# The last own value projection moved behind the key transposes, and the last norm and first two experts cut into two halves of 256 tokens

## The chip, the cores and the metric

The kernel runs on 1 core of one Trainium2 chip. The metric is device time of one execution in microseconds (us): the median of several runs. A single profiled execution stands beside them. Durations in the text come from its trace.

Engines are named as in the profile: PE is TensorE (PEld its weight loads), DVE is VectorE, ACT is ScalarE, POOL is GpSimd, SP is SyncE, whose queue issues every DMA here.

## The reference, cut to what matters

Two layers over 512 tokens (2 batches of 256) of width 512. Layer 0 is a quantised product with the context and a feed-forward net with 4-bit weights. Layer 1 is cross attention (32 query heads, 8 key/value heads, keys from 512 context rows and the 256 own rows of a batch) and a mixture of 16 experts with 2 chosen, plus a shared net. The change is in layer 1.

```python
kv = jnp.concatenate([context, latents], axis=1)
q = rms_norm(latents @ Wq);  k = rms_norm(kv @ Wk);  v = kv @ Wv
probs = softmax(q @ k.T / sqrt(128));  out = (probs @ v) @ Wo
...
x = x + _L1_xattn_ref(_layernorm(x, axis=-1), ctx_4096, ...)
x = x + _L1_ffn_ref(_layernorm(x, axis=-1), ...)
# ffn: logits = x2 @ gate_w.T -> softmax -> top 2
#      each expert: silu(x2 @ g.T) * (x2 @ u.T) @ d.T, summed with the router's weights
```

## The kernel before, in words

Five engine programs are written out by hand and meet only in semaphores; nothing reorders them. Precise products are made from 16-bit halves: every operand is split into a high part (`_hi`, a copy by ACT) and a remainder (`_lo`, a subtraction by DVE, or by POOL for the probabilities), and `product` runs three matmuls for each block of 128 (`PARTS`).

**The own rows.** After the feed-forward net of layer 0, a loop over four tiles `t` of 128 tokens (`z = CT + t`) projects keys (`project_keys`, 24 matmuls of 512 columns) and values (`project_values`, 24 matmuls, into PSUM banks `GATE`, `UP`), normalises the keys (`key_rms`, `norm_keys`) and transposes them (`transpose_keys`, 8). In the last tile the queries of group 0 are mixed in: `project_queries` (12 matmuls for a head), `sum_squares` (8 matmuls of one column for a head), evictions by `query_out` on ACT (three activations; the second may not overwrite `q_sq_hi` before `sum_squares` of the head before has read it) and `query_lo` on DVE. `wq_part(1, ..)` and `wq_lo(1, ..)` split the query weights of group 1.

**The attention.** For each of 8 groups there are 16 steps `n`: `score` (3 matmuls of 512 and 3 of 256 columns), `row_maximum` and `negate_maximum` on DVE, the exponential on ACT, `probs_high` on ACT, the remainder on POOL, a DMA transpose on SP. Attending (`attend`) comes 8 to 10 steps behind, the output projection (`project_out`) 12 to 15, and `add_attention` on DVE 13 to 16 behind. `due` says what falls in a step. `next_queries` makes the queries of the next group in one bank, `Q_BANK`. After the last group a tail of 13 steps drains the pipeline, with `project_out` going through two banks in turn.

**The last norm and the experts.** In the tail DVE weaves the layer norm of the first two token tiles (`front`) between additions; `back` does the last two when all is added. PE transposes the result (`transpose_ln`), ACT and DVE split it (`ln_lo`), and the experts follow: `expert_in` (24 matmuls: 12 for the gate, 12 for the up part), `route` (the router), `expert_out` (12), and on DVE `expert_lo` (remainder of weights), the product of gate and up, and `add_expert`. Expert 0 and 1 are written ahead of the loop.

## Time and profile before

| | |
|---|---|
| median of 3 runs (range) | 964.33 us (963.97 to 965.97) |
| the profiled execution, its own time | 961.18 us |
| its span, first to last instruction | 959.0 us |
| mean granted TensorE clock | 0.990 of full |
| busy: PE, DVE, ACT, POOL | 887.4, 764.8, 636.8, 220.2 us |

The clock is given as a share of 2.4 GHz; 0.50 is the lower level, 1.2 GHz. A busy engine is not one that sets the time: in each stage it must be read which wait ends last. The idle time that a row prints in square brackets is that of its engine just before the row, with what ended it.

### The profile page before, as it was taken

What the parts mean: (1) busy time and instruction counts of PE and PEld (TensorE: products, weight loads), DVE (VectorE), ACT (ScalarE), POOL (GpSimd) and SP (SyncE); (2) the same over time, 40 slices, a digit from 0 to 9 for tenths busy, and PEclk for the clock granted to TensorE, in tenths of its full rate; (3) what the DMA queues carried; (4) which work ended last, traced back from release to release, by engine and by line L of the source; (5) the groups of instructions that cost most, each with busy time, mean ns of one, the idle gap of its engine ahead of it and who ended that gap; (6) DMA issues with size and microseconds to landing.
All of it is one profiled execution on the core that took longest, in us unless ns stands there. A gap on an engine that the chain in (4) does not pass through costs nothing.

```text
span 959.0 us, 14228 instructions
## 1 busy us (share of the span) xinstructions
PE 887.4 (93%) x4248; PEld 422.0 (44%) x4248; DVE 764.8 (80%) x1366; ACT 636.8 (66%) x936; POOL 220.2 (23%) x147
## 2 busy tenths in 40 slices
PE   2898999999999878999999999999999879999998
PEld 1443444444454434444544444454544334444443
DVE  7999999999585567888788788878778876777776
ACT  6766989897276578777787777877777815333331
POOL 0000000000000035545445454454545500000000
PEclk9999999999999979999999999999999998999999
DMA  8532343342110039886877677678669762233301
GB/s 328 172 94 84 114 132 101 101 126 66 44 66 1 0 76 188 137 165 140 175 156 157 126 166 157 127 162 162 127 131 184 150 180 66 99 100 113 111 4 44
DMA packets 222212, 115.86 MB, mean 121 GB/s; under 512 B 203232, under 2 KB 203232, under 8 KB 222176
## 3 DMA queue, kind: packets, MB, share of 16 engines
q1 hardware_dynamic: 222176, 115.41, 51.0%
q8 instruction: 19, 0.31, 0.1%
q14 instruction: 17, 0.14, 0.0%
HBM read 64.01 MB, written 1.05 MB: 68 GB/s over the span
## 4 chain that ended last, share of the span: by engine, by line
issue 58%; POOL 21%; PE 17%; DVE 2%; ACT 1%; DMA 1%; POOLq 0%; SPq 0%; DVEq 0%; ACTq 0%
POOL arena L437 21%; PE psum L751 17%; ACT arena L443 1%; DMA arena<-wo 1%; DVE arena L1434 0%; DVE arena L1525 0%; POOLq L436 0%; DVE arena L1156 0%; SPq L372 0%; ACT arena L684 0%; DVE arena L1367 0%; DVE row_max L1407 0%; DVE bn L1139 0%; DVE arena L1426 0%; DVE arena L1534 0%
## 5 line engine op out<-in xcount | busy, mean ns | idle before, releaser
L751 PE MATMUL psum<-arena 128*128 128x512 f16 x2640 | 601.2, 381 | 31.9 <-DVE arena L1361 8.9
L751 PEld LDWEIGHTS psum<-arena 128*128 128x128 f16 (+1 forms) x2640 | 254.8, 98 | 345.3 <-issue 48.5
L437 POOL TENSOR_TENSOR arena<-arena 128x768 f16<-128x768 f32 x128 | 218.7, 1709 | 549.3 <-ACT arena L443 549.3
L443 ACT ACTIVATE arena<-arena 128x768 f16<-128x768 f32 (+2 forms) x220 | 193.4, 898 | 100.7 <-DVE arena L1531 72.5
L684 ACT ACTIVATE arena<-psum,neg_max,rq_now 128x768 f32<-128x768 f32 x128 | 126.9, 991 | 83.0 <-DVE neg_max L1416 81.4
L1407 DVE TENSOR_REDUCE row_max<-psum 128x1 f32<-128x768 f32 x128 | 122.1, 954 | 50.4 <-PE psum L976 49.5
L1187 DVE SCALAR_TENSOR_TENSOR arena<-arena 128x768 f32<-128x768 f32 x168 | 148.4, 952 | 2.3 <-ACT arena L504 2.2
L975 PE MATMUL psum<-arena 128*128 (+1 forms) x384 | 133.4, 383 | 1.3 <-ACT arena L684 1.1
L504 ACT ACTIVATE arena<-arena,curve_b 128x1536 f32<-128x1536 int32 (+1 forms) x84 | 127.8, 1566 | 5.2 <-DVE arena L1187 4.4
L443 ACT ACTIVATE arena<-psum 128x512 f16<-128x512 f32 (+3 forms) x126 | 72.6, 585 | 73.6 <-PE psum L751 62.5
L976 PE MATMUL psum<-arena 128*128 (+1 forms) x384 | 105.5, 275 | 0.0
L809 PE MATMUL psum<-arena 128*128 128x512 f32 x224 | 98.5, 593 | 2.6 <-DVE arena L1187 2.6
L1434 DVE SCALAR_TENSOR_TENSOR arena<-psum,inv_sum,arena 128x512 f32<-128x512 f32 x128 | 95.4, 745 | 4.6 <-PE psum L751 2.6
L809 PEld LDWEIGHTS psum<-arena 128*128 128x128 f32 x224 | 42.5, 190 | 56.2 <-issue 51.9
L1439 DVE SCALAR_TENSOR_TENSOR arena<-arena 128x1536 f16<-128x1536 f32 x20 | 35.1, 1757 | 35.2 <-ACT arena L443 35.2
L975 PEld LDWEIGHTS psum<-arena 128*128 (+1 forms) x384 | 37.6, 98 | 45.6 <-ACT arena L684 3.5
L1525 DVE SCALAR_TENSOR_TENSOR arena<-psum,combine,arena 128x512 f32<-128x512 f32 x80 | 54.3, 744 | 0.0
L816 PE MATMUL psum<-arena 128*128 128x512 f32 x112 | 51.0, 598 | 1.3 <-DVE arena L1274 1.3
L976 PEld LDWEIGHTS psum<-arena 128*128 (+1 forms) x384 | 37.7, 98 | 14.2
L1416 DVE TENSOR_SCALAR neg_max<-row_max,rq_now 128x1 f32<-128x1 f32 x128 | 27.4, 214 | 6.4 <-DVE rq_v L1382 1.2
L1367 DVE SCALAR_TENSOR_TENSOR arena<-arena 128x1024 f16<-128x1024 f32 x16 | 20.2, 1260 | 15.1 <-ACT arena L443 15.1
L816 PEld LDWEIGHTS psum<-arena 128*128 128x128 f32 x112 | 20.7, 190 | 24.3 <-issue 20.1
(125 smaller groups left out, 550.5 us busy)
## 6 DMA issues: line engine op xcount, KB each, us to landing
arena<-experts SPq DMA_DIRECT2D x20, 768.0 KB, 4.4
arena<-codes SPq DMA_DIRECT2D x14, 768.0 KB, 6.1
arena<-absmax SPq DMA_DIRECT2D x28, 384.0 KB, 5.0
arena<-wq SPq DMA_DIRECT2D x8, 1024.0 KB, 6.2
arena<-wo SPq DMA_DIRECT2D x16, 512.0 KB, 4.5
arena<-ctx_t SPq DMA_DIRECT2D x2, 1024.0 KB, 10.7
arena<-wv SPq DMA_DIRECT2D x2, 1024.0 KB, 12.8
arena<-ctx SPq DMA_DIRECT2D x2, 1024.0 KB, 15.0
```

What stands on the lines that cost most here:

```text
L437: pool.tensor_tensor(lo, probs[n % 2], hi, ALU.subtract).then_inc(probs_split, 1)
L443: nc.scalar.activation(o, i, ACT.Copy, scale=scale).then_inc(done, 1)
L504: nc.scalar.activation(target[name], source[name], ACT.Abs if name == "bend" else ACT.Square, scale=CURVES[name][0], bias=curve_b[:, f:f + ...
L684: nc.scalar.activation(probs[n % 2], SCORE[n % 2], ACT.Exp, scale=rq_now[:, h * TT + s:h * TT + s + 1], bias=neg_max[:, n % 4:n % 4 + 1], ...
L751: m = nc.tensor.matmul(o, lhs(a, k), rhs(b, k), start=first and n == 0, stop=last and n == total - 1)
L809: m = nc.tensor.matmul(o, w0[b][:, c + k * P:c + (k + 1) * P], xnT32[:, k, :], start=k == 0, stop=k == KD - 1)
L816: m = nc.tensor.matmul(DOWN[t], h0[b][:, t * P:(t + 1) * P], w0[b][:, 2 * D:3 * D], start=first, stop=True, skip_group_check=True)
L975: nc.tensor.matmul(o[:, 0:CTX], q, key_head(KTc[kb], g, b * CTX, CTX), start=p == 0, stop=p == parts - 1)
L976: m = nc.tensor.matmul(o[:, CTX:KEYS], q, key_head(KTl[kb], g, b * (KEYS - CTX), KEYS - CTX), start=p == 0, stop=p == parts - 1)
L1187: vec.scalar_tensor_tensor(o[:, r], in0[:, r], scalar, in1[:, r], op0, op1).then_inc(terms_combined, 1)
L1407: return step.did(vec.tensor_reduce(row_max[:, c], SCORE[n % 2], AX, ALU.max))
L1434: vec.scalar_tensor_tensor(x_res[:, s, :], PROJ[h % 2], inv_sum[:, c:c + 1], x_res[:, s, :], ALU.mult, ALU.add)\
```

## The change

It has two parts, in different places of the program.

At the end of the own rows, `project_values` of the last tile (with its evictions by ACT and DVE) no longer stands in the loop; it comes after the transposes of the last keys. The split of group 1's query weights on DVE, which stood behind the first maximum of the attention, now stands ahead of it, and the last value remainders with it. `sum_squares` of heads 0, 1 and 2 move; that of head 2 now stands behind the value projection. The last keys are transposed into `KV0`, `KV1`.

At the end of the attention, the last four output projections get banks of their own (`TAIL_BANKS`), the norm of the first 256 tokens is made earlier by DVE, its transposes are evicted apart, the remainder is made by POOL, and the gate and up products of experts 0 and 1 are made in two halves of 256 columns each. The weights of expert 1 are loaded at step 10 of the last group, not after step 15, and split at the start of the tail.

```diff
-        KEY_BANKS = (... (KV0, KV1), (GATE, UP))
+        KEY_BANKS = (... (KV0, KV1), (KV0, KV1))
+        TAIL_BANKS = (bank[5], bank[4], bank[6], bank[7])
+        EARLY, LATE = slice(0, TOK // 2), slice(TOK // 2, TOK)
# SP
-                    if n == STEPS - 1 and last:
+                    if n == 10 and last:
                         load_expert(1, 1)
# POOL, behind its attention loop
+            for k in range(KD):
+                pool.wait_ge(early_copied, k + 1)
+                pool.wait_ge(early_hi, k + 1)
+                pool.tensor_tensor(xnT[1][:, k, EARLY], early32[:, k, :], xnT[0][:, k, EARLY], ALU.subtract).then_inc(early_lo, 1)
# ACT, own rows
-                values_hi(z, own_values(0, t), (GATE, UP))
+                else:
+                    values_hi(z, own_values(0, t), (GATE, UP))
...
             wq_part(1, 0)
             wq_part(1, 1)
+            values_hi(z, own_values(0, TT - 1), (GATE, UP))
# ACT, tail
+            expert_hi(1, 1)
             for n in range(STEPS, LAST):
                 ...
-            expert_hi(1, 1)
+            for k in range(KD):
+                act.wait_ge(early_transposed, k + 1)
+                copy(early32[:, k, :], LN_BANK2[k][:, EARLY], 1.0, early_copied)
+                copy(xnT[0][:, k, EARLY], LN_BANK2[k][:, EARLY], 1.0, early_hi)
             for k in range(KD):
                 act.wait_ge(ln_transposed, 2 * KD + k + 1)
-                copy(xnT[0][:, k, :], LN_BANK2[k], 1.0, ln_hi)
+                copy(xnT[0][:, k, LATE], LN_BANK2[k][:, LATE], 1.0, ln_hi)
# PE, own rows, last tile
-                    sum_squares(0, 0)
-                project_values(z, own_rows(t), (GATE, UP))
-                if t == TT - 1:
-                    sum_squares(0, 1)
+                if t < TT - 1:
+                    project_values(z, own_rows(t), (GATE, UP))
                 transpose_keys(z - 1, KEY_BANKS[t + 1], (z - 1) % 2)
+            sum_squares(0, 0)
             for h in range(2, GROUP):
                 queries_read(h - 1)
                 project_queries(h, Q0_BANK[h])
+                if h == 2:
+                    sum_squares(0, 1)
+            transpose_keys(z, KEY_BANKS[TT + 1], z % 2)
+            project_values(z, own_rows(TT - 1), (GATE, UP))
             sum_squares(0, 2)
-            transpose_keys(z, KEY_BANKS[TT + 1], z % 2)
# PE, project_out
-                wait_past(pe, attn_added, GROUP * S + h - 1)
+                tail = isinstance(S, int) and S == KVH * TT - 1
+                if not tail or h >= 2:
+                    wait_past(pe, attn_added, GROUP * S + h - (3 if tail else 1))
+                o = TAIL_BANKS[h] if tail else PROJ[h % 2]
# PE, behind the tail
-            transpose_ln(LN_BANK2, 3 * TT, early=2, of=xn_last)
-            expert_in(0, 0)
-            route()
-            expert_in(1, 1)
+            def expert_in_half(e, tokens, done=(None, None), wait_for=lambda k: None):
+                for j in range(2):
+                    product(bank[4 + 2 * e + j][:, tokens], lambda a, k: e_w[e][a][:, k * 2 * P + j * P:k * 2 * P + (j + 1) * P],
+                            lambda b, k: xnT[b][:, k, tokens], range(KD), done[j], wait_for=wait_for if j == 0 else lambda k: None)
+            transpose_ln(LN_BANK2, 3 * TT, range(2), xn_last, early_transposed)
+            pe.wait_ge(attn_added, STEPS * KVH - 2)
+            early_expert(0)
+            pe.wait_ge(early_hi, KD)
+            transpose_ln(LN_BANK2, 3 * TT, range(2, TT), xn_last)
+            pe.wait_ge(attn_added, STEPS * KVH)
+            early_expert(1)
+            expert_in_half(0, LATE, (e_gate_done, e_up_done), late_split)
+            route()
+            expert_in_half(1, LATE, (e_gate_done, e_up_done))
# DVE
             keys_lo(z, key_tile(0, z), key_tile(1, z), KEY_BANKS[TT + 1])
+            wq_lo(1, 0)
+            wq_lo(1, 1)
+            values_lo(z, own_values(0, TT - 1), own_values(1, TT - 1), (GATE, UP))
...
-                    if first and n == 0:
-                        wq_lo(1, 0)
-                        wq_lo(1, 1)
...
-                if n > STEPS + 4:
-                    for _ in range(3):
+                if n in (STEPS + 4, STEPS + 5):
+                    for _ in range(6):
                         next(front, None)
-                if n == LAST - 2:
+                if n == STEPS + 6:
                     run(front)
+                if n == STEPS + 1:
+                    expert_lo(1, 1)
+                if n == LAST - 5:
                     dve.wait_ge(attn_added, STEPS * KVH - GROUP)
                     next(back)
             run(back)
-            ln_lo(2 + KD, LN_BANK2)
-            expert_lo(1, 1)
+            ln_lo(2 + KD, LN_BANK2, LATE)
```

(`early_expert(e)` waits for the expert's weights and calls `expert_in_half(e, EARLY, wait_for=early_split)`, which waits for ACT's and POOL's block k.)

Three places show what moved. The first is PE at the end of the own rows. Before, behind the transposes of the third tile's keys, come the queries of heads 2 and 3 (12 matmuls each), the squares of head 2 and the transposes of the last keys:

```order
L829 MATMUL psum<-ident,arena 128x128 [waits k_normed,k_copied]
L829 MATMUL psum<-ident,arena 128x128 x7
L751 MATMUL psum<-arena 128x512 [waits q_split,q_squared,q_hi]
L751 MATMUL psum<-arena 128x512 x11
...
L913 MATMUL psum<-ones_hi,q_sq_hi 128x1 [waits sumsq_read,sq_split,q_squared]
...
L829 MATMUL psum<-ident,arena 128x128 [waits k_normed,v_split,v_hi]
```

Now, from the queries of head 3 on, PE has this:

```order
L759 MATMUL psum<-arena 128x512 [waits q_split,q_squared,q_hi]
L759 MATMUL psum<-arena 128x512 x11
L837 MATMUL psum<-ident,arena 128x128 [waits k_normed,k_split,k_hi]
L837 MATMUL psum<-ident,arena 128x128 x7
L759 MATMUL psum<-arena 128x512 [waits v_split,v_hi]
L759 MATMUL psum<-arena 128x512 x23
L921 MATMUL psum<-ones_hi,q_sq_hi 128x1 [waits sumsq_read,sq_split,q_squared]
```

The 24 matmuls of the last values, which stood ahead of the first rows shown of before, are now behind the last transposes, and the squares of head 2 behind them.

The second place is DVE at the start of the attention, from the remainders of the last keys to the reciprocal root of the next heads. Before:

```order
L1289 SCALAR_TENSOR_TENSOR arena<-psum,w_qk,arena 128x4x128 [waits k_hi] x2
L1407 TENSOR_REDUCE row_max<-psum 128x1 [waits scores_ready]
L1382 TENSOR_SCALAR rq_v<-psum 128x8 [waits q_sumsq]
L1416 TENSOR_SCALAR neg_max<-row_max,rq_now 128x1 [waits dve_step,rq_ready,sumsq_read]
L1361 SCALAR_TENSOR_TENSOR arena<-arena 128x1024 [waits wq_hi] x2
L1110 TENSOR_SCALAR rq_next<-rq_v 128x8
```

and now:

```order
L1323 SCALAR_TENSOR_TENSOR arena<-psum,w_qk,arena 128x4x128 [waits k_hi] x2
L1395 SCALAR_TENSOR_TENSOR arena<-arena 128x1024 [waits wq_hi] x2
L1233 SCALAR_TENSOR_TENSOR arena<-psum,arena 128x512 [waits v_hi] x2
L1445 TENSOR_REDUCE row_max<-psum 128x1 [waits scores_ready]
L1416 TENSOR_SCALAR rq_v<-psum 128x8 [waits q_sumsq]
L1454 TENSOR_SCALAR neg_max<-row_max,rq_now 128x1 [waits dve_step,rq_ready,sumsq_read]
L1144 TENSOR_SCALAR rq_next<-rq_v 128x8
```

The two weight remainders and the two value remainders stand ahead of the first row maximum; nothing large is left between it and the second.

The third place is PE behind the last output projections, before (transposes of the first two token tiles, of the last two, then expert 0):

```order
L736 MATMUL psum<-ident,arena 128x128 [waits x_normed,probs_ready]
L736 MATMUL psum<-ident,arena 128x128 x7
L741 MATMUL psum<-ident,arena 128x128 [waits x_normed]
L741 MATMUL psum<-ident,arena 128x128 x7
L751 MATMUL psum<-arena 128x512 [waits ln_hi,ln_ready,ew_split,ew_hi]
```

and now:

```order
L749 MATMUL psum<-ident,arena 128x128 [waits x_normed,probs_ready]
L749 MATMUL psum<-ident,arena 128x128 x7
L759 MATMUL psum<-arena 128x256 [waits early_hi,ew_split,early_lo,ew_hi,attn_added]
...
L759 MATMUL psum<-arena 128x256 x14
L749 MATMUL psum<-ident,arena 128x128 [waits x_normed,early_hi]
L749 MATMUL psum<-ident,arena 128x128 x7
L759 MATMUL psum<-arena 128x256 [waits early_hi,ew_split,early_lo,ew_hi,attn_added]
```

24 matmuls of 256 columns (expert 0, first tokens) now stand between the two sets of transposes, and 24 more of expert 1 behind the second.

## Rows read from the trace of the kernel before

**Rows 1.** Stretches of the span: busy time of each engine, clock, DMA.

```profile
400.00:500.00 100.00, 95.92 (x542) 47.67 (x540) 81.18 (x150) 76.33 (x124) 49.05 (x30) 1.00 0.80 156
```

**Rows 2.** Timeline of PE, 318 to 358 us: start, length, instructions, idle before.

```profile
319.84 5.34 PE L751 MATMUL psum<-arena 128*128 128x512 f16 x24
...
333.16 0.16 PE L913 MATMUL psum<-ones_hi,q_sq_hi 128*128 128x1 bf16 x1 [1.68 <-issue]
...
337.36 0.16 PE L913 MATMUL psum<-ones_hi,q_sq_hi 128*128 128x1 bf16 x1 [2.93 <-DVE arena L1289]
...
342.27 4.66 PE L751 MATMUL psum<-arena 128*128 128x512 f16 x12 [0.70 <-DVE arena L1361]
...
352.74 0.27 PE L976 MATMUL psum<-arena 128*128 128x256 f16 x1
352.85 0.38 PE L975 MATMUL psum<-arena 128*128 128x512 f16 x1
```

**Rows 3.** Timeline of ACT, 318 to 358 us.

```profile
333.53 0.60 ACT L620 ACTIVATE q_sq_hi<-psum 128x512 bf16<-128x512 f32 x1 [1.43 <-PE psum L914]
...
341.03 0.99 ACT L684 ACTIVATE arena<-psum,neg_max,rq_now 128x768 f32<-128x768 f32 x1 [2.07 <-DVE neg_max L1416]
...
346.74 0.99 ACT L684 ACTIVATE arena<-psum,neg_max,rq_now 128x768 f32<-128x768 f32 x1 [3.75 <-DVE neg_max L1416]
...
350.04 1.00 ACT L684 ACTIVATE arena<-psum,neg_max,rq_now 128x768 f32<-128x768 f32 x1
```

**Rows 4.** Timeline of DVE, 318 to 358 us.

```profile
325.85 0.69 DVE L1199 SCALAR_TENSOR_TENSOR arena<-psum,arena 128x512 f16<-128x512 f32 x1 [1.90 <-ACT arena L443]
328.75 1.41 DVE L1289 SCALAR_TENSOR_TENSOR arena<-psum,w_qk,arena 128x512 f16<-128x512 f32 x2 [2.21 <-ACT arena L536]
...
335.86 1.40 DVE L1289 SCALAR_TENSOR_TENSOR arena<-psum,w_qk,arena 128x512 f16<-128x512 f32 x2
339.69 0.96 DVE L1407 TENSOR_REDUCE row_max<-psum 128x1 f32<-128x768 f32 x1 [2.43 <-PE psum L976]
...
340.91 2.35 DVE L1361 SCALAR_TENSOR_TENSOR arena<-arena 128x1024 f16<-128x1024 f32 x2
343.18 1.61 DVE L1110 TENSOR_SCALAR rq_next<-rq_v 128x8 int32<-128x8 int32 x1
```

**Rows 5.** Timeline of POOL, from 342 us.

```profile
343.07 1.69 POOL L437 TENSOR_TENSOR arena<-arena 128x768 f16<-128x768 f32 x1 [340.93 <-ACT arena L443]
```

**Rows 6.** Timeline of PE, 762 to 825 us.

```profile
786.34 1.04 PE L736 MATMUL psum<-ident,arena 128*128 128x128 f32 x8
791.59 1.97 PE L741 MATMUL psum<-ident,arena 128*128 128x128 f32 x8 [4.21 <-DVE arena L1156]
793.78 6.78 PE L751 MATMUL psum<-arena 128*128 128x512 f16 x24 [0.22 <-DVE arena L1353]
```

**Rows 7.** Timeline of DVE, 755 to 825 us.

```profile
777.04 1.27 DVE L1139 BATCH_NORM_STATS2 bn<-arena 128x6 f32<-128x512 f32 x2
...
787.80 0.69 DVE L1139 BATCH_NORM_STATS2 bn<-arena 128x6 f32<-128x512 f32 x1
...
790.53 1.00 DVE L1156 TENSOR_SCALAR arena<-arena,mv,ln_r 128x512 f32<-128x512 f32 x2
...
800.67 0.69 DVE L1531 SCALAR_TENSOR_TENSOR arena<-psum,arena 128x512 f32<-128x512 f32 x1 [3.58 <-PE psum L751]
...
809.69 0.69 DVE L1531 SCALAR_TENSOR_TENSOR arena<-psum,arena 128x512 f32<-128x512 f32 x1 [0.22 <-issue]
```

**Rows 8.** Timeline of ACT, 755 to 825 us.

```profile
758.79 1.06 ACT L443 ACTIVATE arena<-arena 128x1024 f16<-128x1024 f32 x1 [2.08 <-DMA arena<-wo]
...
792.31 2.06 ACT L443 ACTIVATE arena<-psum 128x512 f16<-128x512 f32 x4 [10.80 <-PE psum L741]
```

**Rows 9.** Timeline of PE, 808 to 850 us.

```profile
840.04 10.15 PE L751 MATMUL psum<-arena 128*128 128x512 f16 x46 [1.90 <-DVE arena L1525]
```

**Rows 10.** The loads of expert weights, from SP's issue to landing (line L376).

```profile
DMA to landing us min/median/max: 4.0/4.4/8.7
```

More of the change, by code:

```diff
@@ L730, in _, with transpose_ln @@
         def _(pe):
[L731 to L733 removed]
+            def transpose_ln(banks, normed, tiles=range(TT), of=xn, done=ln_transposed):
+                pe.wait_ge(x_normed, normed + tiles[-1] + 1)
                 for k in range(KD):
[L735 to L740 removed]
+                    for t in tiles:
                         m = nc.tensor.transpose(banks[k][:, t * P:(t + 1) * P], of[:, t, k * P:(k + 1) * P], ident[:, :])
[L742 removed]
+                    m.then_inc(done, 1)
             def product(o, lhs, rhs, ks, done=None, first=True, last=True, wait_for=lambda k: None):
```

55 lines of the change are left out of this document (30 added, 25 removed).

## The prediction

> **What bounds the kernel now.** I first read the stretches: between 400 and 500 us PE is busy 95.92 of 100 us at the full clock [rows 1]. Nothing in the body of the attention is touched by the change, so it can only win or lose where PE idles, at the two seams. The timelines of PE show them. At the start of the attention PE idles 1.68 us before the squares of head 2, 2.93 us before the first score, and 0.70 us before the queries of group 1 [rows 2]; ACT, which makes the exponentials, waits 2.07 us for its first and 3.75 us for its second [rows 3]. At the end PE idles 4.21 us before the transposes of the last two token tiles [rows 6]. The clock follows: 24 matmuls that take 5.34 us in one place [rows 2] take 6.78 us behind that pause [rows 6], and 12 take 4.66 us at 342.27 [rows 2], where the half rate would make 12 x 0.43 = 5.2 us and the full rate 2.6.
>
> The profiled execution took 961.18 us with a span of 959.0 us; the median of the runs is 964.33 us, 3.15 above it. I make the sum on the trace and take it off the median. A measurement of this kernel tells about 0.2% (1.9 us) from no change.
>
> **First seam, up to the first exponential.** PE has the same work, in another order. A matmul of 512 columns costs 5.34 / 24, about 0.216 us from start to start [rows 2]. The 24 of the last values no longer start at 319.84. So the queries of head 2 run 319.84 to 322.4 (12 x 0.216), the squares of head 1 need 0.2, the queries of head 3 end at 325.3. The transposes of the last keys wait until DVE has read the third tile's keys out of the same banks; that pair of remainders stood at 328.75 [rows 4], behind ACT's eviction of the second value half, whose remainder is at 325.85 [rows 4]. With the values gone that chain no longer waits for their 5.2 us of matmuls, only for ACT's squares of head 1; I take 4.7 us off, so the pair ends near 325.5. Transposes to 326.4, values 24 x 0.216 = 5.2 to 331.65, squares of head 2 to 331.85. Behind these squares ACT is queued: it may not overwrite `q_sq_hi` for head 3 before. That wait is new in its place and is priced here: ACT's row at 333.53 [rows 3] moves to 332.0, 1.5 us earlier. From there to the first score the chain is the same (two activations, the last keys on ACT, their remainders on DVE, 335.86 [rows 4]; 337.36 - 333.53 = 3.8 us [rows 2, 3]): PE starts the score at 335.85 instead of 337.36.
>
> DVE then no longer goes straight to the first row maximum. It makes two weight remainders, 2.35 us [rows 4], and two value remainders, 2 x 0.69 less overlap = 1.25 [rows 4]: 335.7 + 3.6 = 339.3. The maximum stood at 339.69 [rows 4]. So the first exponential gains only 0.4 to 0.5 us, 341.03 to 340.55 [rows 3].
>
> **First seam, second exponential.** Before, between the first and the second maximum lay the 2.35 us and a tiny operation (L1110) of 1.61 us [rows 4], which lies beside POOL's first subtraction, 343.07 and 1.69 long [rows 5]. Both leave the stretch: what remains is a maximum of 0.96 [rows 4] and six operations of about 0.2, and POOL starts no earlier than 342.5. The second exponential comes 2.05 us behind the first, at 342.6, where it stood at 346.74 [rows 3]: 4.1 us. The third is ACT's own (the first step's copy and the three activations of a query), 350.04 - 346.74 = 3.3 us behind the second [rows 3], if the queries of group 1 are projected by 344.5. They wait for the last value remainder (339.3) and, at half rate, would end at 339.65 + 12 x 0.43 = 344.8; at full rate 342.2. So the 4.1 us pass into the attention, where everything follows relative to that. Cover gone: the values' evictions on ACT (2 of 0.6 us) now end at 337.2, with the table load behind them at 338.5, 2 us ahead of need. **Term: 4.1 us**; ends 1.5 (only the earlier score) and 4.6.
>
> **Second seam, up to the norm.** In the tail DVE does the first half's norm in larger pieces, starting at 775.6 instead of 777.04 [rows 7], pays 1.76 for expert 1's weights where it idled, and ends the first half's norm at 781.2, before the last out remainder. It therefore reaches the last four additions at 783.7; with four banks they follow each other every 0.66 us to 786.45. The last statistics start at 786.5 instead of 787.80 [rows 7]: 1.3 us. The chain from them to PE's transposes is 791.59 - 787.80 = 3.8 us [rows 6, 7], giving 790.3.
>
> **Something new stands beside it.** ACT evicts 256 columns twice for each of 4 blocks. Four of 512 take 2.06 us [rows 8], 0.49 apart; for 256 I take 0.36 (between half of it and all of it), eight are 2.8 us, from 785.05 to 787.9. POOL subtracts 256 columns; 768 cost 1.69 [rows 5]; I take 0.6 each, bounds 0.56 (in proportion) and 1.69. Its last ends at 788.5. PE's early half of expert 0 ends at 788.6 + 0.3 + 12 x 0.11 = 790.3. A matmul of 256 columns is 0.11 from start to start (352.74 to 352.85 [rows 2]); a chain of such alone has no row, so its ends are 0.11 and, as for 512 columns, 0.216.
>
> POOL's work lies from 785.9 to 788.5, and DVE's eleven small norm steps from 787.1 to 789.2. The row of L1110 says what that costs: 1.61 us beside POOL's 1.69 [rows 4, 5]. Two POOL operations of 0.6 are left, each may hold one step: +0.9 us, ends 0 and 1.3. The late transposes start at 791.15.
>
> The Trainium skill (SBUF — State Buffer, section "SBUF: two separate sides") says that VectorE and GpSimd share a pair of ports as an exclusive lock held for a whole instruction, against VectorE operations with two SBUF inputs or in a two-port mode. By it the root's steps are blocked as in L1110's row; without it the sum would be 0.9 us better, so row and rule both go into the 0.9.
>
> **Second seam, from the transposes on.** Transposes 8 x 0.13 = 1.04 [rows 6], expert 1's early half 24 x 0.108 = 2.6, which covers ACT's and DVE's splitting of the late half (done 2 us after the transposes start), expert 0's late half 2.6. Its up part is read 0.3 us after: 791.15 + 1.0 + 2.6 + 2.6 + 0.3 = 797.6. That product stood at 800.67 [rows 7]: **term 3.1 us.** It decides: from it the router and the next DVE product at 809.69 [rows 7], and DVE runs on without waiting for PE until PE waits for DVE's addition at 840.04, 1.90 us [rows 9]. PE itself gains more (half of expert 1 is done), and stands waiting: for `logits_read`, 5.3 us behind the product, about 1.5 us of the saved time. Ends of this term: -2.1 (each 256-column matmul on the path, 48 of them, costs 0.216) and 4.0 (no blocking).
>
> **The load of expert 1** enters SP's queue between the transposes of steps 10 and 11, three instructions behind the last `wo` load, for which ACT already waits 2.08 us [rows 8]. It lands in 4.0 to 8.7 us [rows 10], before ACT wants it at 768. I cost it at nothing, since it is issued behind the `wo` load; where transfers meet, a load is late by up to 8.7 - 4.4 = 4.3 us [rows 10], which is the other bound.
>
> **Sum.** 4.1 + 3.1 = 7.2 us: 961.18 to 954.0 for a profiled execution, 964.33 - 7.2 = **957.1 us** as median.
>
> **Rivals.**
> - *The clock drops between the halves.* After the early transposes PE gets three matmuls at a time, 0.33 busy in 0.7, for about 3 us. Against it: after a first pause of 1.1 us the pauses are of 0.4, where 4.21 us stood in one piece [rows 6]. For it: pauses of 1.68 and 2.93 us around only 1.3 us of work were enough to find the 12 matmuls at 342.27 slow [rows 2]. Cost 1.0 to 1.7 us: 958.3. Chance 0.22.
> - *The first seam gives only the 1.5 us of the earlier score*, because the third exponential waits for `Q_BANK`'s queries or DVE for POOL: 959.7. Against it the 2.35 us that leave DVE. Chance 0.10.
> - *POOL is the new bound*: a short subtraction costs as a long one, 4 x 1.69 = 6.8 us; expert 0's early half ends at 794.2, the late transposes behind it, the second term goes to 0: 960.2. Chance 0.08.
> - *The `wo` load lands later*, by about half of that bound, 2.1 us: 959.2. Chance 0.08.
> - *Slower*: PE stays at half rate into the attention. It now idles 4.0 us in one piece (331.85 to 335.85) ahead of the first score, where it had 1.68 and 2.93, and before its rate came back only about 9 us after it restarted, with 12 matmuls in 4.66 us on the way [rows 2]. Each us of attention at half rate costs 0.96 us [rows 1]; with 7.2 gained, it is slower by over 0.2% from 9.5 us of half-rate attention on, 966.2 at that point. Against it: PE has work with hardly a gap from 335.85 to beyond 342. Chance 0.03.
> - The main case has 0.46; 0.03 is left for more (no blocking, 956.2 and below).
>
> **Numbers.** The range reaches from 955.3 (both upper ends, 4.6 + 4.0, and a little noise) to 960.4 (the POOL case). The main case's own range is 956.0 to 958.2. Faster by over 0.2%: all but the slower case and half of the cases in which two losses meet, 0.93; within: 0.04; slower: 0.03.
>
> **What the profile of the changed kernel would show.** The squares of head 2 near 331.7; the first score near 335.9; exponentials near 340.6, 342.6 and 345.9. At the end, times less 4.1: last statistics 1.3 us earlier, a norm chain stretched by one or two long small operations, 256-column matmuls 0.11 apart, the first expert product 3.1 us earlier, a PE pause before `expert_out(0)`, and again a pause at the fourth expert. I am wrong if the third exponential waits for something other than ACT, if the clock row is 0.50 after 786 us, or if PE waits for POOL long after its transposes.

## The result, and the profile after

The changed kernel takes 955.97 us (median of 5 runs, 954.40 to 958.58), the kernel before on the same chip 963.97 (5 runs, 962.80 to 965.97): ratio 0.9916, 95% interval 0.9897 to 0.9936, that is 8.0 us less. Predicted were 957.1 and 7.2 less. The profiled execution of the changed kernel took 957.05 us, its span is 955.3, its mean clock 0.995.

The two traces can't be laid over each other as they are. The first row is before, the second after, PE near 82 us, in code that the change does not touch (columns as in [rows 2]):

```profile
81.84 7.13 PE L809 MATMUL psum<-arena 128*128 128x512 f32 x16 [2.65 <-DVE arena L1187]
```
```profile
81.99 8.83 PE L817 MATMUL psum<-arena 128*128 128x512 f32 x16 [2.64 <-DVE arena L1221]
```

Behind the same pause the same 16 matmuls take 1.70 us longer. So I read each seam against a fixed point ahead of it: for the first seam ACT's copy of the second query, for the second ACT's copy of the outputs of the tile before the last. In the kernel before they are

```profile
318.72 0.60 ACT L443 ACTIVATE arena<-psum 128x512 f16<-128x512 f32 x1 [1.01 <-PE psum L751]
...
772.75 0.60 ACT L443 ACTIVATE arena<-psum 128x512 f16<-128x512 f32 x1 [4.36 <-PE psum L751]
```

**First seam.** ACT after; the first row is the fixed point (1.82 later than before), the others answer to [rows 3]:

```profile
320.54 0.60 ACT L452 ACTIVATE arena<-psum 128x512 f16<-128x512 f32 x1 [1.02 <-PE psum L759]
...
333.82 0.60 ACT L629 ACTIVATE q_sq_hi<-psum 128x512 bf16<-128x512 f32 x1 [5.49 <-PE psum L922]
...
342.26 0.99 ACT L694 ACTIVATE arena<-psum,neg_max,rq_now 128x768 f32<-128x768 f32 x1 [2.04 <-DVE neg_max L1454]
...
344.26 0.99 ACT L694 ACTIVATE arena<-psum,neg_max,rq_now 128x768 f32<-128x768 f32 x1
...
347.56 1.00 ACT L694 ACTIVATE arena<-psum,neg_max,rq_now 128x768 f32<-128x768 f32 x1
...
353.96 0.99 ACT L694 ACTIVATE arena<-psum,neg_max,rq_now 128x768 f32<-128x768 f32 x1 [1.85 <-DVE neg_max L1454]
```

Less the 1.82, the first three exponentials come 0.59, 4.30 and 4.30 us earlier than in [rows 3]; the wait of 3.75 us is gone. The fifth (the last row) comes only 2.80 earlier than its row of before, which is shown below. DVE shows the first part (it answers to [rows 4]): the weight and value remainders now stand ahead of the first maximum, and no operation of over 0.3 us is left between the first maximum and the second at 343.03. The operation that is held beside POOL has not gone: it is the last row here, beside POOL's subtraction of 344.30 to 345.94. But it now stands behind the second maximum, and the third exponential waits for ACT's own work and not for it.

```profile
336.14 1.40 DVE L1323 SCALAR_TENSOR_TENSOR arena<-psum,w_qk,arena 128x512 f16<-128x512 f32 x2
337.46 2.35 DVE L1395 SCALAR_TENSOR_TENSOR arena<-arena 128x1024 f16<-128x1024 f32 x2
339.73 1.28 DVE L1233 SCALAR_TENSOR_TENSOR arena<-psum,arena 128x512 f16<-128x512 f32 x2
340.93 0.94 DVE L1445 TENSOR_REDUCE row_max<-psum 128x1 f32<-128x768 f32 x1
...
344.34 1.63 DVE L1157 SCALAR_TENSOR_TENSOR rq_t<-rq_t 128x8 f32<-128x8 f32 x1
```

PE and the stretches (columns as in [rows 1]; the clock is the third number from the end) show the second part:

```profile
337.65 0.16 PE L921 MATMUL psum<-ones_hi,q_sq_hi 128*128 128x1 bf16 x1 [3.87 <-DVE arena L1323]
...
348.55 2.72 PE L759 MATMUL psum<-arena 128*128 128x512 f16 x6 [2.00 <-DVE arena L1409]
```
```profile
336.00:342.00 6.00, 4.35 (x23) 2.28 (x24) 5.95 (x9) 4.21 (x6) 0.00 (x0) 0.72 0.00 0
...
348.00:354.00 6.00, 5.45 (x28) 2.58 (x29) 3.25 (x6) 3.46 (x7) 3.28 (x2) 0.72 0.86 159
```

PE's work for the first score (the squares of head 3, then the score) starts 1.53 earlier, less the 1.82. Behind it the clock is at its lower level for part of the stretch, as before. It falls once more in 348 to 354: the six matmuls behind a pause of 2.00 us take 2.72 us. In the kernel before, the same six, and the fifth exponential behind them, are

```profile
351.03 1.46 PE L751 MATMUL psum<-arena 128*128 128x512 f16 x6 [2.00 <-DVE arena L1375]
```
```profile
354.94 0.99 ACT L684 ACTIVATE arena<-psum,neg_max,rq_now 128x768 f32<-128x768 f32 x1 [0.35 <-DVE neg_max L1416]
```

That is where the fifth exponential lost 1.5 us.

**Second seam.** DVE, POOL, ACT and PE after, answering to [rows 5 to 8]:

```profile
783.19 3.38 DVE L1473 SCALAR_TENSOR_TENSOR arena<-psum,inv_sum,arena 128x512 f32<-128x512 f32 x4
786.61 0.69 DVE L1173 BATCH_NORM_STATS2 bn<-arena 128x6 f32<-128x512 f32 x1
...
787.55 0.17 DVE L1180 TENSOR_SCALAR ln_v<-mv 128x2 f32<-128x2 f32 x1
...
796.89 0.69 DVE L1569 SCALAR_TENSOR_TENSOR arena<-psum,arena 128x512 f32<-128x512 f32 x1 [4.13 <-PE psum L759]
```
```profile
784.95 2.56 POOL L446 TENSOR_TENSOR arena<-arena 128x256 f16<-128x256 f32 x4 [15.55 <-ACT arena L452]
```
```profile
772.03 0.60 ACT L452 ACTIVATE arena<-psum 128x512 f16<-128x512 f32 x1 [2.98 <-PE psum L759]
...
784.14 2.32 ACT L452 ACTIVATE arena<-psum 128x256 f32<-128x256 f32 x8 [4.71 <-PE psum L749]
```
```profile
785.76 3.69 PE L759 MATMUL psum<-arena 128*128 128x256 f16 x24 [1.00 <-DVE arena L1473]
790.48 1.06 PE L749 MATMUL psum<-ident,arena 128*128 128x128 f32 x8 [1.03 <-DVE arena L1190]
791.38 5.40 PE L759 MATMUL psum<-arena 128*128 128x256 f16 x48
```

The first expert product (796.89) stands 24.86 us behind the fixed point (772.03), before 27.92 (800.67 - 772.75): 3.06 us. PE's two pauses are of 1.0 us where one of 4.21 stood, and its clock is 1.00 in all of 774 to 804. From the product to the end of the span it is 158.41 us, before 158.33. PE's pause for the router's logits is 1.59 us, that at the fourth expert 1.89 (1.90 in [rows 9]), ACT's wait for `wo` 2.12 (2.08 in [rows 8]).

### The profile page after: what moved, and what is told of

Its sections match the earlier page's. It is cut to its first block, busy times and chain, and to the rows that moved or that the text cites. A ratio compares the mean times of both kernels' runs of the same rounds, so it can differ in the third digit from the quotient of the medians.

```text
span 955.3 us, 14349 instructions
## 1 busy us (share of the span) xinstructions
PE 887.7 (93%) x4296; PEld 426.2 (45%) x4296; DVE 763.7 (80%) x1366; ACT 638.3 (67%) x944; POOL 222.8 (23%) x151
## 4 chain that ended last, share of the span: by engine, by line
issue 59%; POOL 21%; PE 13%; DVE 4%; ACT 1%; DMA 1%; POOLq 0%; SPq 0%; DVEq 0%; ACTq 0%
POOL arena L441 21%; PE psum L759 13%; DVE arena L1563 1%; ACT arena L452 1%; DVE arena L1473 1%; DMA arena<-wo 1%; POOLq L440 0%; DVE arena L1478 0%; DVE arena L1569 0%; DVE arena L1572 0%; DVE bn L1173 0%; DVE arena L1190 0%; SPq L376 0%; ACT arena L694 0%; ACT L721 0%
## 5 line engine op out<-in xcount | busy, mean ns | idle before, releaser
L759 PE MATMUL psum<-arena 128*128 128x512 f16 (+1 forms) x2688 | 601.2, 376 | 32.1 <-DVE arena L1395 8.4
L759 PEld LDWEIGHTS psum<-arena 128*128 128x128 f16 (+1 forms) x2688 | 258.8, 98 | 340.3 <-issue 45.3
L452 ACT ACTIVATE arena<-psum 128x512 f16<-128x512 f32 (+5 forms) x134 | 74.1, 570 | 67.7 <-PE psum L759 58.2
L817 PEld LDWEIGHTS psum<-arena 128*128 128x128 f32 x224 | 43.1, 193 | 57.4 <-issue 53.0
L1409 DVE SCALAR_TENSOR_TENSOR arena<-psum,arena 128x512 f32 (+1 forms) x32 | 22.0, 686 | 12.9 <-ACT arena L630 11.8
```

The source lines that it names most:

```text
L452: nc.scalar.activation(o, i, ACT.Copy, scale=scale).then_inc(done, 1)
L759: m = nc.tensor.matmul(o, lhs(a, k), rhs(b, k), start=first and n == 0, stop=last and n == total - 1)
L817: m = nc.tensor.matmul(o, w0[b][:, c + k * P:c + (k + 1) * P], xnT32[:, k, :], start=k == 0, stop=k == KD - 1)
```

## The experiments

Ratios are against the kernel before on the same chip. In this table each profiled execution is cut at the fixed points: from the first to the second (first seam and attention), from there to the first expert product (second seam), and from that to the end.

| kernel | to the 2nd point | second seam | rest | time, us | ratio (95%) |
|---|---|---|---|---|---|
| before | 454.03 | 27.92 | 158.33 | 963.97 | 1 |
| changed | 451.49 | 24.86 | 158.41 | 955.97 | 0.9916 (0.9897 to 0.9936) |
| first seam alone | 451.56 | 28.13 | 158.37 | 959.13 | 0.9956 (0.9942 to 0.9971) |
| second seam alone | 454.00 | 24.87 | 158.37 | 958.93 | 0.9954 (0.9940 to 0.9967) |
| weights behind the maximum | 455.66 | 24.87 | 158.45 | 959.73, one run | |
| experts at full width | 450.88 | 27.77 | 158.40 | 957.56, one run | |
| full width, 15 matmuls in the pause | 451.18 | 27.02 | 158.33 | 959.15, one run | |
| full width, pause covered | 452.21 | 25.67 | 158.36 | 956.83, one run | |
| POOL beside the norm | 452.21 | 28.25 | 158.45 | 961.47, one run | |
| squares between the value halves | 447.70 | 24.87 | 158.39 | 953.12 | 0.9868 (0.9850 to 0.9887) |
| the same, second time | 449.46 | 24.86 | 158.40 | 953.75 | 0.9900 (0.9879 to 0.9921) |
| the same, pauses filled | 449.30 | 24.85 | 158.35 | 954.46 | 0.9885 (0.9868 to 0.9903) |
| squares between, one block ahead | 449.24 | 23.64 | 158.35 | 952.36 | 0.9886 (0.9860 to 0.9911) |

The rest agrees within 0.12 us in all of them. The second seam repeats within 0.02 us where it is the changed one; as it was before it reads 27.92 and 28.13. The attention's stretch varies more: six kernels with the same first seam read 450.88, 451.18, 451.49, 451.56, 452.21 and 452.21. Against 454.03 and 454.00 with the first seam as before, that is 1.8 to 3.2 us less, and not the 4.30 us by which the second exponential comes earlier. PE has two pauses of 1.7 to 2.0 us at the start of the attention, four steps apart. In each of these six executions the clock falls behind one of the two; in both executions with the first seam as before it holds behind both. Whether the new order brings the fall with it is not shown.

**The first seam alone** (the changed kernel with everything behind the attention as before).

```diff
-            early_expert(0)            # and what belongs to the halves, the early norm,
-            early_expert(1)            # TAIL_BANKS and the earlier load of expert 1
+            expert_in(0, 0)
+            route()
+            expert_in(1, 1)
```

> Only the first part of the change: last value projection behind the key transposes, split of group 1's query weights ahead of the first maximum. Theory: the two seams are independent and this one is worth 4.3 us by the trace (from ACT's copy of the second query to the second exponential 28.0 us before, 23.7 expected), less 1.5 us in executions in which the clock falls after the 2 us pause at step 3: the median 3 to 4.5 us below before. Rival: the first seam gives only the 1.5 us of the earlier score, and the rest of the measured 8 us comes from the second seam: 1 to 2 us below before.

Measured: 4.2 us less (2.8 to 5.6). The first three exponentials stand 21.73, 23.73 and 27.02 us behind the fixed point, before 22.31, 28.02 and 31.32: the last two 4.3 earlier. The fifth keeps this, but the ninth comes 3.64 us behind the eighth, where it was 2.38 before (362.67 and 365.05). The clock falls here too, only at the second of the two pauses:

```profile
358.39 1.77 PE L753 MATMUL psum<-arena 128*128 128x512 f16 x6 [2.00 <-DVE arena L1383]
```
```profile
363.64 0.99 ACT L686 ACTIVATE arena<-psum,neg_max,rq_now 128x768 f32<-128x768 f32 x1 [1.69 <-DVE neg_max L1428]
```

So this execution reaches the second fixed point only 2.47 us earlier than before, less than the 4.2 of the runs; the runs without a trace don't show where the rest lies. The second seam is 28.13, as long as before within 0.21.

**The second seam alone** (the own rows and DVE's order at the start of the attention as before).

```diff
-                else:
-                    values_hi(z, own_values(0, t), (GATE, UP))
+                values_hi(z, own_values(0, t), (GATE, UP))
...
-            project_values(z, own_rows(TT - 1), (GATE, UP))
```

> Only the second part: four banks, early half of the norm, POOL's remainder, halves of experts 0 and 1, earlier load of expert 1. Theory: 3.1 us by the trace (from ACT's out copy before the last-but-one attended tile to the first expert product 27.9 us before, 24.9 expected), so the median 2.5 to 4 us below before, and with the first part alone it adds up to the 8.0 us of the whole change within the noise of 1.5 us. Rival: most of the 8 us is here, 6 to 7 us below before.

Measured: 4.4 us less (3.2 to 5.8) in the runs, above the 2.5 to 4 expected, and 3.05 in the trace, just below that interval. The exponentials stand where they stood before. Ratios multiply to 0.9956 x 0.9954 = 0.9910, the whole has 0.9916: the parts add up.

**The weight remainders behind the first maximum again.**

```diff
-            wq_lo(1, 0)
-            wq_lo(1, 1)
             values_lo(z, own_values(0, TT - 1), own_values(1, TT - 1), (GATE, UP))
...
                     negate_maximum(g, n, m)
+                    if first and n == 0:
+                        wq_lo(1, 0)
+                        wq_lo(1, 1)
```

> The changed kernel with the two remainders of group 1's query weights put back behind the first maximum, and nothing else. Theory: the second exponential gained because these 2.35 us left the way between two maxima. Here the first exponential comes up to 2.3 us earlier than in the changed kernel (the score is ready, only the value remainders stand before the maximum), the second comes at the same place or up to 1.6 us later, since POOL's first subtraction again falls on DVE's tiny operation behind the weights. Rival: the gain came from the earlier score; then the second exponential comes 2 us earlier than in the changed kernel as well.

DVE, POOL and ACT of this kernel; the fixed point is at 319.02:

```profile
339.36 2.35 DVE L1395 SCALAR_TENSOR_TENSOR arena<-arena 128x1024 f16<-128x1024 f32 x2
341.63 1.61 DVE L1144 TENSOR_SCALAR rq_next<-rq_v 128x8 int32<-128x8 int32 x1
```
```profile
341.52 1.69 POOL L441 TENSOR_TENSOR arena<-arena 128x768 f16<-128x768 f32 x1 [339.38 <-ACT arena L452]
```
```profile
339.48 0.99 ACT L694 ACTIVATE arena<-psum,neg_max,rq_now 128x768 f32<-128x768 f32 x1 [0.78 <-DVE neg_max L1452]
...
345.19 0.99 ACT L694 ACTIVATE arena<-psum,neg_max,rq_now 128x768 f32<-128x768 f32 x1 [3.75 <-DVE neg_max L1452]
```

The first exponential comes 1.26 us earlier than in the changed kernel (20.46 behind the fixed point, not 21.72), the second 2.45 later (26.17, not 23.72; at most 1.6 later was expected), with the 3.75 us wait of [rows 3] back. From the first to the second it is 5.71 us, exactly as before (346.74 - 341.03), and 2.00 in the changed kernel. The pair that [rows 4] held, 2.35 of remainders and the operation held beside POOL, is what lay between the exponentials, and moving the remainders is what took it out.

**The experts at full width** (no half products; the early norm, the free banks and POOL's subtraction stay).

```diff
-            early_expert(0)
             pe.wait_ge(early_hi, KD)
             transpose_ln(LN_BANK2, 3 * TT, range(2, TT), xn_last)
             pe.wait_ge(attn_added, STEPS * KVH)
-            early_expert(1)
-            expert_in_half(0, LATE, (e_gate_done, e_up_done), late_split)
+            pe.wait_ge(early_lo, KD)
...
+            expert_in_half(0, slice(0, TOK), (e_gate_done, e_up_done), late_split)
             route()
-            expert_in_half(1, LATE, (e_gate_done, e_up_done))
...
+            expert_in_half(1, slice(0, TOK), (e_gate_done, e_up_done))
```

> The changed kernel with experts 0 and 1 in full width of 512 columns behind both sets of transposes; the early norm, the four banks, POOL's remainder and the earlier load stay. Theory: the halves are the larger piece of the second seam. The early half of expert 0 filled a wait, so here 24 matmuls of 512 columns (5.2 us) stand between the late transposes and the first product instead of 48 of 256 (5.2 us), but nothing covers the splitting of the late half: the product comes 0.9 to 1.5 us later than in the changed kernel, more if the clock falls in the longer pause (up to 1.7 us). Rival: the halves are what the seam is worth, and the product comes 3 us later, at the place of before.

```profile
788.08 1.94 PE L749 MATMUL psum<-ident,arena 128*128 128x128 f32 x8 [5.72 <-DVE arena L1193]
789.81 7.47 PE L759 MATMUL psum<-arena 128*128 128x512 f16 x24
```

PE waits 5.72 us in one piece, and behind it the transposes take 1.94 instead of 1.06 and the 24 matmuls 7.47 instead of 5.3: the product is 2.91 us later than in the changed kernel. That is the rival's 3 us, but also the theory's 1.5 with a fall of the clock on top, so it does not decide between them. The halves are nearly the whole second seam. But work and clock went away together here; the next two part them.

**Full width, with matmuls in the pause whose result nothing reads**, first 15:

```diff
...
+            for _ in range(15):
+                nc.tensor.matmul(bank[4], e_w[0][0][:, 0:P], e_w[0][0][:, 0:TOK], start=True, stop=True)
             pe.wait_ge(early_hi, KD)
```

> The kernel with the first two experts' input products at full width, with 15 matmuls whose result nothing reads put into PE's pause of 5.72 us before the last transposes. The outputs are computed as before. It parts two things which the halves bring together: work done during the norm, and a clock that stays up. The full-width kernel had its first expert product 2.9 us later than the changed kernel, with its 24 matmuls in 7.47 us instead of 5.3. Theory: the clock is 1.00 here behind the transposes, the 24 take 5.3 us and the transposes 1.0 instead of 1.9, so the product comes about 2.5 to 3 us earlier than at full width without these matmuls, that is within 0.5 us of the changed kernel: the gain of the halves is then mostly the clock. Rival: the gain is the 12 half-width matmuls of expert 0 done ahead; then the product stays 1.3 to 2.9 us later than in the changed kernel.

The theory's condition was not met: 2.21 us of pause were left, the transposes took 1.06 but the 24 still 7.03, and PE stood 0.37 for ACT's split. The product came 0.75 earlier than at full width alone and 2.16 later than in the changed kernel. That number is in the rival's range, but as the clock was down for the 24 it says nothing for the rival. So once more, with the pause covered:

```diff
-            for _ in range(15):
+            for _ in range(25):
...
             transpose_ln(LN_BANK2, 3 * TT, range(2, TT), xn_last)
+            for _ in range(4):
+                nc.tensor.matmul(bank[4], e_w[0][0][:, 0:P], e_w[0][0][:, 0:TOK], start=True, stop=True)
```

> The first two experts' input products at full width, with 25 matmuls whose result nothing reads ahead of the last transposes (5.4 us, as long as PE's pause) and 4 behind them. The outputs are computed as before. With 15 such matmuls a pause of 2.21 us was left, the 24 took 7.03 us and the first product came 27.02 us behind ACT's copy of the last outputs, where the changed kernel has 24.86. Theory (what the halves give the first product is the clock and nothing else: 24 matmuls of 512 columns are as long as 48 of 256): with no pause the 24 take 5.3 us and the product comes 24.9 to 25.6 us behind the copy; the 4 matmuls of 0.216 behind the transposes cover ACT's splitting and cost up to 0.4. Rival: the clock stays down in spite of the matmuls, or the splitting of the late half is what sets the product: 26.5 or more.

```profile
783.80 5.57 PE L1118 MATMUL psum<-arena 128*128 128x512 f16 x25
789.42 1.06 PE L749 MATMUL psum<-ident,arena 128*128 128x128 f32 x8
790.32 1.03 PE L1122 MATMUL psum<-arena 128*128 128x512 f16 x4
791.19 5.34 PE L759 MATMUL psum<-arena 128*128 128x512 f16 x24
```

The second seam takes 25.67 us (24.9 to 25.6 was expected), of which the four matmuls are 0.87. They stand where PE would else wait for ACT's split, 0.37 us with the 15 matmuls above. So I estimate 25.67 - 0.87 + 0.37, about 25.2, without them, where the halves have 24.86: at equal clock the halves bring the first product about 0.3 us. 48 matmuls of 256 columns are as long as 24 of 512; what they do is to fill the pause, so that the clock stays up, and to cover the split of the late half. Not run was the kernel before with nothing but such matmuls in its pause of 4.21 us, which would tell how much of the second seam needs the rest of the change.

**POOL busy beside the small norm steps** (four subtractions more, result unread).

```diff
+            for k in range(KD):
+                pool.tensor_tensor(spare[:, k, :], early32[:, k, :], xnT[0][:, k, EARLY], ALU.subtract)
```

> The whole change, with four more POOL subtractions of 128x256 (0.64 us each, result unread) behind the early ones, so that POOL is busy while DVE makes the small steps of the last norm. In the changed kernel POOL ended 0.04 us before them and nothing was held up. Theory (one DVE operation on SBUF held per POOL instruction, as in the row of 1.61 us beside 1.69): two to four of the small steps take 0.4 to 0.6 us instead of 0.16, and the late transposes start 0.9 to 2 us later than the 18.45 us behind ACT's copy of the last outputs that they took. Rival: operations on 128x2 or 128x4 elements are too small to be held; the transposes start where they did, within 0.2 us.

```profile
788.43 0.61 DVE L1183 TENSOR_SCALAR ln_v<-mv 128x2 f32<-128x2 f32 x1
789.07 0.59 DVE L1147 TENSOR_SCALAR ln_r<-ln_v 128x2 int32<-128x2 int32 x1
789.70 0.58 DVE L1151 SCALAR_TENSOR_TENSOR ln_t<-ln_r 128x2 f32<-128x2 f32 x1
790.32 0.59 DVE L1154 TENSOR_TENSOR ln_t<-ln_t,ln_v 128x2 f32<-128x2 f32 x1
790.94 0.16 DVE L1158 SCALAR_TENSOR_TENSOR ln_r<-ln_t,ln_r 128x2 f32<-128x2 f32 x1
```
```profile
788.34 2.56 POOL L449 TENSOR_TENSOR arena<-arena 128x256 f16<-128x256 f32 x4
```
```profile
793.08 1.77 PE L752 MATMUL psum<-ident,arena 128*128 128x128 f32 x8 [2.75 <-DVE arena L1193]
794.64 6.41 PE L762 MATMUL psum<-arena 128*128 128x256 f16 x48
```

Four steps on two elements per partition take 0.58 to 0.61 instead of 0.16, one for each POOL instruction, and the fifth, behind POOL's end at 790.90, takes 0.16 again; the transposes start 1.73 later (20.18 behind the fixed point, not 18.45). And the pause of PE grows from 1.03 to 2.75, behind which the transposes take 0.7 and the 48 matmuls 1.0 longer: 3.39 us in all, of which half (0.7 + 1.0) is the clock. The rule of the Trainium skill (SBUF — State Buffer, section "SBUF: two separate sides"), an exclusive lock for a whole instruction, is what these rows look like.

**The squares of head 2 between the two halves of the values.** In the changed kernel ACT waits 5.49 us for them.

```diff
-            project_values(z, own_rows(TT - 1), (GATE, UP))
+            project_value_half(z, 0, own_rows(TT - 1), (GATE, UP))
             sum_squares(0, 2)
+            project_value_half(z, 1, own_rows(TT - 1), (GATE, UP))
```

> The whole change, with the squares of head 2 moved between the two halves of the last token tile's values instead of behind both. In the changed kernel ACT stands 5.49 us waiting for these squares. Theory (the chain to the first exponential runs squares, two activations of head 3, last keys, their remainders, score): the squares are summed 12 matmuls (2.6 us) earlier, so the first score and all exponentials come 2 to 2.6 us earlier, unless DVE's queue (weight and value remainders) is what the first maximum waits for; then the gain is 0.5 to 1 us. All of it passes into the attention: ratio to the kernel before 0.989 to 0.991, about 953.5 to 955.5. Rival: the wait moves to the second half of the values' evictions (they come behind the last keys on ACT), and the first exponential stays: 956.

```profile
331.03 0.60 ACT L629 ACTIVATE q_sq_hi<-psum 128x512 bf16<-128x512 f32 x1 [2.89 <-PE psum L922]
...
339.48 0.99 ACT L694 ACTIVATE arena<-psum,neg_max,rq_now 128x768 f32<-128x768 f32 x1 [2.04 <-DVE neg_max L1455]
```
```profile
355.81 1.45 PE L759 MATMUL psum<-arena 128*128 128x512 f16 x6 [2.00 <-DVE arena L1410]
```

The fixed point is at 320.34, so every exponential up to the third comes 2.58 us earlier than in the changed kernel, and the fifth 4.08: PE's pause ahead of the squares of head 3 is 1.25 instead of 3.87, and in this execution the clock is 1.00 from 312 to 360. Of the ten traces of this study that have the changed order of the own rows and nothing put into the two pauses, it is the only one in which the clock fell behind neither of the two, and its attention stretch is the shortest of all, 447.70. Twice measured: 953.12 and 953.75 us. By the ratios, each against the kernel before on its own chip, that is 4.6 and 1.5 us below the changed kernel. The first interval lies wholly below that of the changed kernel, the second overlaps it.

**The same with matmuls in two pauses whose result nothing reads** (5 ahead of the squares of head 3, 9 in a pause of 2.00 us at the attention's fourth step).

```diff
+            fill(bank[0], 5)
             for done in (k_hi, k_split):
                 pe.wait_ge(done, 2 * (CT + TT))
...
+                    if first and n == 3:
+                        fill(bank[7], 9)
                     if h == 3 and has_q and s < TT - 1:
```

> The kernel with the squares between the halves, and matmuls whose result nothing reads put into two pauses of PE at the first seam: 5 ahead of the first score, 9 ahead of the queries of group 1. The outputs are computed as before. Theory: the half clock in the 12 matmuls behind the score and behind the third score's pause costs 1.5 us in the profile of the changed kernel; with PE kept busy the granted clock is 1.00 through the first seam, the fifth exponential comes 3.3 us behind the fourth or sooner and the time falls by 1 to 1.5 us against the kernel without them. Rival: the added matmuls lie in the way of the score or of the queries (each 0.216 us) and cost what the clock gives: no difference.

```profile
355.86 2.72 PE L759 MATMUL psum<-arena 128*128 128x512 f16 x6 [2.00 <-DVE arena L1417]
```

Refuted as an improvement: 954.46 us, 1.3 more than without (the intervals overlap). The start of the attention has two pauses of 2.00 us, four steps apart, and the nine matmuls fill the first. Up to the second every exponential stands within 0.1 us of where it stood without; behind the second the clock falls here, where it held in the profile shown just above. PE had been busier until then, not less.

**One block ahead of the last transposes** (the gate block of expert 1's early half, into PE's pause of 1.03 us).

```diff
             early_expert(0)
+            pe.wait_ge(attn_added, STEPS * KVH)
...
+            expert_in_half(1, EARLY, blocks=range(1))
             pe.wait_ge(early_hi, KD)
             transpose_ln(LN_BANK2, 3 * TT, range(2, TT), xn_last)
             pe.wait_ge(attn_added, STEPS * KVH)
-            early_expert(1)
+            expert_in_half(1, EARLY, blocks=range(1, 2))
```

> The kernel with the squares between the value halves (0.9868 of the kernel before, 953.1), with one more thing: the gate block of expert 1 for the first 256 tokens (12 matmuls of 256 columns, 1.3 us) is put ahead of the last transposes, into PE's pause of 1.03 us there, and no longer between the transposes and expert 0's late half. Theory: the late transposes start 0.3 us later, the work between them and the first expert product falls from 6.4 to 5.1 us, which still covers ACT's and DVE's splitting of the late half (2 us); the first expert product comes 0.7 to 1.0 us earlier and so does the end: about 952.3. Rival: the splitting is not covered, PE waits for it behind the transposes, and nothing is gained.

> The kernel with the squares of head 2 between the value halves once more, beside the one with a block ahead and on its chip. Ratio to the kernel before 0.985 to 0.989 as measured; the spread of its runs by about 1.6 us, which is one fall of the clock more or less.

```profile
786.58 1.04 PE L749 MATMUL psum<-ident,arena 128*128 128x128 f32 x8
787.45 4.09 PE L759 MATMUL psum<-arena 128*128 128x256 f16 x36
```

The clock at the first pause of 2.00 us, in the kernel with a block ahead and in the one without, whose programs are the same up to there:

```profile
344.19 1.46 PE L759 MATMUL psum<-arena 128*128 128x512 f16 x6 [2.00 <-DVE arena L1414]
```
```profile
344.19 2.72 PE L759 MATMUL psum<-arena 128*128 128x512 f16 x6 [2.00 <-DVE arena L1410]
```

Same start, same pause, and 1.26 us between them. The kernel with the block ahead then loses the same at the second pause (2.72 us for the six matmuls at 354.23), so both have one fall. At the end, PE's pause ahead of the transposes is gone, and the second seam takes 23.64 us, 1.22 less. In the runs it is 952.36 beside 953.75 on the same chip, the lowest median of the study, though not the lowest ratio; the intervals (0.9860 to 0.9911 and 0.9879 to 0.9921) overlap, so that the 1.2 us rest on the trace alone.

## Why the prediction held, and where its terms were off

**Term 1, the first seam (4.1).** Its steps held up to the third exponential. Less the 1.82 us, the squares of head 2 come at 331.62 (331.7 forecast), the score at 335.83 (335.85), the exponentials at 340.44, 342.44 and 345.74 (340.55, 342.6, 345.9). The first seam alone gave 4.2 us in the runs. The kernel with the weights behind the maximum shows the reason, the 2.35 us and the operation held beside POOL. What failed is the step that the 4.1 us pass into the attention, where everything follows relative to that. In the profiled execution 1.5 us were lost again to a fall of the clock at 348, and in the first seam alone 1.3 at its second pause (3.64 - 2.38), for which the prediction had no place. Up to the second fixed point 2.54 and 2.47 us are left, in the six traces of this first seam 1.8 to 3.2.

**Term 2, the second seam (3.1).** The size held (3.06 in the trace), but by luck: two steps were wrong, and their errors cancelled.
- *The last additions.* They were put 0.66 us apart since each had a bank of its own. The row at 783.19 has four in 3.38 us, 0.88 apart ((3.38 - 0.75) / 3): all four add into the same tile and each waits for the one before. The last statistics came 0.47 us earlier, against the fixed points, not 1.3.
- *POOL's hold on the norm steps (+0.9).* It did not happen: POOL's four subtractions (0.64 each, 0.6 forecast) ended at 787.51, and the first small step starts at 787.55. The slower additions had moved the steps back by about as much as POOL needed. The mechanism is real, as the kernel with POOL beside the norm shows (four steps, 1.7 us), but here it cost nothing. 0.83 lost and 0.9 not paid cancelled, and the late transposes start 18.45 us behind the fixed point, 18.40 forecast (791.15 - 772.75).

Behind them all went as forecast: matmuls of 256 columns 0.11 apart, 6.41 us to the product (6.45), PE's wait for the logits 1.59 (1.5), the rest unchanged. ACT's eight evictions of 256 columns took 2.32 us for the 2.8 forecast, off the path. What the working did not name is the reason. It priced the stretch at the full rate, beside before's 6.78 us for 24 matmuls. The covered full-width kernel shows that the rate is nearly all that the halves give the first product. Of the 3.06 us, 0.39 are the earlier start of the transposes; the other 2.67 lie behind it, in transposes and matmuls at the higher rate and the wait for the split that is covered.

**The rivals.** The clock did not drop between the halves (1.00 in 774 to 804), though it does when PE's pause there is 2.75 us instead of 1.03. POOL was not the bound, and the `wo` load came no later (ACT waits 2.12 for it, 2.08 before). The first seam gave more than the 1.5 us of the earlier score: the second exponential came 4.30 earlier, and the third waited for ACT alone. PE did not stay at half rate into the attention: its clock fell behind the 3.87 us pause (4.0 forecast) for a part of 336 to 342, and was back at 342.

**The passage to the median.** The sum was made against a profiled execution that ran 3.15 us below the median, and applied to the median. That gave 7.2 for 8.0 measured. By the two traces the seams give 2.54 + 3.06 = 5.6 us, so that the forecast lies between the traces and the medians, and its nearness to the medians is in part luck. The two profiled executions differ by 4.1 only (961.18 and 957.05), since after's was already 1.82 behind at the first fixed point: it ran 1.1 above its median, for which its slow matmuls at 82 us are enough, and before's ran 2.8 below the median of its five runs here. Falls of the clock in the others would fit that, but no trace holds one of them, so it stays open.

## What to carry to other kernels

Before pricing a move at a seam, read the clock beside each PE pause: filling a pause with work that was due anyway can be worth more through the rate of what follows than through the work itself. After a wait is removed, look at what the engine behind it stands for next. The squares in front of ACT, three code lines, brought the exponentials another 2.6 us forward in the trace, and one block of matmuls in a pause of 1 us the first expert product another 1.2; in the runs the first was worth 1.5 to 4.6 us, the second no more than the intervals leave open. Follow a gain to the end of the stretch: 4.3 us at the second exponential were 1.8 to 3.2 at the end of the attention. Cut a trace at fixed points in untouched code before comparing: two executions differed by 1.8 us before the change was reached.

## What the runs showed of the hardware

- Behind one and the same pause the clock falls in one execution and holds in another: 16 matmuls take 7.13 or 8.83 us behind 2.65 (8.83 at a granted clock of 0.54 and 0.61 in 82 to 84 and 84 to 86); six take 1.45 or 2.72 behind 2.00. Such a fall costs these rows 1.3 to 1.7 us. Matmuls put into the first of two pauses did not prevent it behind the second. Behind the 3.87, 5.72 and 2.75 us of the rows above it fell, behind those of 1.00 and 1.03 around the early half of expert 0 it held.
- A small DVE operation can take as long as the POOL instruction that it meets, 0.58 to 0.61 on two elements per partition beside 0.64, one after the other: four in a row cost 1.7 us. Not every one does: the two BATCH_NORM_AGGREGATE at 788.09 of the same trace, beside the same POOL work, took 0.30 together, as without it.
- Additions into one tile, each waiting for the one before, stand 0.88 us apart on DVE. An operation that does not wait for the addition ahead of it starts 0.66 us behind it (the weight remainder at 769.46 behind the addition at 768.80, in the changed kernel).
